# A two-layer graph network on one core: the order of value products and transposes on TensorE, and sigmoids written as tanh

## The diff under test

On TensorE `value` stands ahead of `transpose` in the period. The two edge sigmoids become `tanh(x/2)`, by `sigmoid(x) = (1 + tanh(x/2)) / 2`: the halves go into weights at setup, the addition of 1 into two VectorE operations that were plain products, and for the vector part of the scalars' output a row of ones in `m_dot` with a row of column sums in `out_dotv` is added, made by one matmul and one copy at setup; the `out_dotv` product is 96 columns wide instead of 64.

```diff
-    ("out_s", 128, 96), ("out_dotv", 96, 64), ("out_vs", 96, 96),
+    ("out_s", 128, 96), ("out_dotv", 97, 96), ("row_of_ones", 128, 97), ("out_vs", 96, 96),
...
+                pe.wait_ge(scaled, 1)
+                pe.matmul(psum[1][0:97, 0:CV], W("row_of_ones"), W("out_s")[:, CS:96], start=True, stop=True).then_inc(bias_ps, 1)
...
-                        ("out_s", "w2_s", 1.0), ("out_dotv", "w2_vv0", r3),
+                        ("out_s", "w2_s", 0.5), ("out_dotv", "w2_vv0", r3),
...
-                        ("av_dotv", r3), ("val_v_next", r2), ("val_v_prev", -r2),
+                        ("av_dotv", r3), ("val_v_sv", 0.5), ("val_v_vs", 0.5), ("val_v_next", r2 / 2), ("val_v_prev", -r2 / 2),
...
+                dve.wait_ge(bias_ps, 2)
+                dve.tensor_copy(W("out_dotv")[96:97, CS:96], psum[1][96:97, 0:CV])
...
-                            pe.matmul(o[:, t, 96:OUT0], m_dot[u][:, e], W("out_dotv"), start=False, stop=False, skip_group_check=True)
+                            pe.matmul(o[:, t, 96:192], m_dot[u][:, e], W("out_dotv"), start=False, stop=False, skip_group_check=True)
...
                         at(ATTEND, attend)
                         node(MESSAGE, node_transpose, 0)
+                        at(ATTEND, value)
                         at(MESSAGE, transpose)
-                        at(ATTEND, value)
                         node(MESSAGE, node_product, 0)
...
-                        nc.scalar.activation(m_s[u][64:128, :], E(u, 2)[64:128, :], ACT.Sigmoid).then_inc(s0["sig_sb"], 1)
+                        nc.scalar.activation(m_s[u][64:128, :], E(u, 2)[64:128, :], ACT.Tanh, scale=0.5).then_inc(s0["sig_sb"], 1)
...
-                        nc.scalar.activation(gate[u][0:96, :], E(u, 2)[0:96, :], ACT.Sigmoid).then_inc(s0["gate_sb"], 1)
+                        nc.scalar.activation(gate[u][0:96, :], E(u, 2)[0:96, :], ACT.Tanh, scale=0.5).then_inc(s0["gate_sb"], 1)
...
-                        v.tensor_tensor(m_s[u][0:64, :], m_s[u][64:128, :], ybc[u][64:128, 0, :], ALU.mult).then_inc(s0["ms_sb"], 1)
+                        v.scalar_tensor_tensor(m_s[u][0:64, :], m_s[u][64:128, :], 1.0, ybc[u][64:128, 0, :], ALU.add, ALU.mult).then_inc(s0["ms_sb"], 1)
...
-                        v.tensor_tensor(valv[u][:], valv[u][:], gate[u][0:96, :], ALU.mult).then_inc(s0["valv_sb"], 1)
+                        v.scalar_tensor_tensor(valv[u][:], gate[u][0:96, :], 1.0, valv[u][:], ALU.add, ALU.mult).then_inc(s0["valv_sb"], 1)
...
-                            last = v.tensor_tensor(m[u][:], valv[u][:], ybc[u][0:96, n, :], ALU.mult)
+                            last = v.tensor_tensor(m[u][0:96, :], valv[u][:], ybc[u][0:96, n, :], ALU.mult)
...
+                    for u in range(2):
+                        v.memset(m_dot[u][96:97, :], 1.0)
...
+    blk("row_of_ones")[64:, 96] = 1.0
...
-        blk("out_dotv")[c::3, :] = g0("Ws_vlin")[64:]
+        blk("out_dotv")[c:96:3, 0:64] = g0("Ws_vlin")[64:]
```

More of the change, by code:

```diff
@@ L435, in build @@
                 lv, gate, valv = two("lv", [P, GROUP]), two("gate", [100, GROUP]), two("valv", [96, GROUP])
-                m_s, m_vs, m_dot, m_next, m_prev = (two("m_" + n, [128 if n == "s" else 96, GROUP])
+                m_s, m_vs, m_dot, m_next, m_prev = (two("m_" + n, [{"s": 128, "dot": 97}.get(n, 96), GROUP])
                                                     for n in ("s", "vs", "dot", "next", "prev"))
```

## The computation

```python
m1_s, m1_v = _cg_tp(msg_s, msg_v, y0, y1, ...)
...
val_s = m1_s @ Ws_val
val_v = jnp.einsum('ecx,cd->edx', m1_v, Wv_val)
val_v = val_v * jax.nn.sigmoid(val_s @ Wg)[..., None]
val_s = jax.nn.sigmoid(val_s)
m2_s, m2_v = _cg_tp(val_s, val_v, y0, y1, w2_ss, w2_sv, w2_vs, w2_vv0, w2_vv1)
hs = (m2_s @ Ws_vlin).reshape(e, H, AS_)
hv = jnp.einsum('ecx,cd->edx', m2_v, Wv_vlin).reshape(e, H, AV, 3)
```

## Where the time went without the edit

| what | value |
|---|---|
| median of the runs | 2606.59 us |
| the profiled execution: its time, its span | 2607.23 us, 2605.4 us |
| busy over the whole span | PE 2258.5 us (87%), DVE 2087.0 (80%), ACT 1675.8 (64%), POOL 1571.2 (60%) |
| busy in 27.00 us of the first stage (from 727.00 to 754.00 us) | PE 24.62, DVE 24.32, ACT 21.94, POOL 16.83 us |
| mean granted TensorE clock from 20 to 1360 us | 0.97 of full speed |

### Profiler output for the unedited kernel

One profiled execution on the slowest core, in us unless ns is written; L12 is line 12 of the kernel. 1 busy time (PEld: TensorE's weight loads), 2 busy tenths in 40 slices (PEclk: granted clock), 3 DMA queues, 4 the chain that ended last, 5 costly groups with the idle time before them and its releaser, 6 DMA issues. The chain is left out here.

```text
span 2605.4 us, 51942 instructions
## 1 busy us (share of the span) xinstructions
PE 2258.5 (87%) x12618; PEld 1621.3 (62%) x12618; DVE 2087.0 (80%) x6508; ACT 1675.8 (64%) x3360; POOL 1571.2 (60%) x1374
## 2 busy tenths in 40 slices
PE   0898998999989989899899189999959999999993
PEld 0565665666655655666556178888856666666662
DVE  1788888898888988888888378888837888888883
ACT  0687787887788877888877156776643444444442
POOL 2565655656556556565564046666654878888884
PEclk9899999999999999999999599999979999999997
DMA  5555655555556555565556156677746566666671
GB/s 153 155 168 155 172 165 153 172 162 170 158 158 175 163 160 163 157 173 165 157 167 137 35 176 217 225 229 232 231 139 175 165 177 184 178 187 192 178 203 47
DMA packets 270565, 438.20 MB, mean 168 GB/s; under 512 B 90850, under 2 KB 106792, under 8 KB 270290
## 3 DMA queue, kind: packets, MB, share of 16 engines
q1 hardware_dynamic: 192818, 299.07, 39.0%
q0 software_dynamic: 48896, 73.00, 11.2%
q10 hardware_dynamic: 28800, 65.55, 7.0%
HBM read 280.26 MB, written 171.76 MB: 173 GB/s over the span
## 5 line engine op out<-in xcount | busy, mean ns | idle before, releaser
L573 POOL TENSOR_TENSOR r<-q,half 128x4 f32<-128x4 f32 x100 | 102.4, 1024 | 372.0 <-DVE q L947 372.0
L547 POOL DMA_INDIRECT xg<-in_x,sidx x208 | 235.6, 1132 | 101.8 <-issue 61.5
L1166 POOL DMA_INDIRECT x<-x1d,tidx x200 | 224.6, 1123 | 91.7 <-issue 70.7
L1507 POOL DMA_INDIRECT out_rows<-od,tidx x200 | 223.9, 1120 | 57.0 <-issue 56.7
L547 POOL DMA_INDIRECT xg<-in_x,didx x208 | 222.2, 1068 | 56.8 <-issue 56.8
L1494 POOL DMA_INDIRECT xg<-x,sidx x200 | 208.5, 1043 | 65.6 <-issue 60.1
L599 PE MATMUL banks<-r,w_sb 80*96 80x512 f32 (+1 forms) x500 | 243.1, 600 | 0.4 <-DVE p_s L813 0.4
L743 ACT ACTIVATE x1n<-xn,shift,r 128x160 f32<-128x160 f32 x400 | 175.4, 509 | 60.7 <-ACT outn L775 32.8
L1636 ACT ACTIVATE agg<-banks 128x192 f32<-128x192 f32 x200 | 66.2, 331 | 189.4 <-PE banks L1586 189.4
L612 PE MATMUL banks<-id_sb,z 128*96 128x128 f32 (+1 forms) x600 | 93.0, 316 | 106.1 <-DVE h_sb L894 53.2
L775 ACT ACTIVATE outn<-un,shift,r 128x160 f32<-128x160 f32 x400 | 174.6, 513 | 0.0
(11 more groups left out here) (234 smaller groups left out, 7277.5 us busy)
## 6 DMA issues: line engine op xcount, KB each, us to landing
ybc<-edge_rows SPq DMA_DIRECT2D x250, 192.0 KB, 5.2
xn<-in_x SPq DMA_DIRECT2D x100, 320.0 KB, 3.8
x<-x1n ACTq DMA_DIRECT2D x100, 320.0 KB, 3.5
out_rows<-outn ACTq DMA_DIRECT2D x100, 320.0 KB, 2.2
ybc<-edge_rows SPq DMA_DIRECT2D x100, 256.0 KB, 4.3
dline<-dst_line SPq DMA_DIRECT2D x100, 256.0 KB
self_rows<-selfo SPq DMA_DIRECT2D x50, 384.0 KB, 2.4
selfo<-self_rows SPq DMA_DIRECT2D x50, 384.0 KB, 5.7
```

The costliest lines, as they stand in the source:

```text
L547: pool.indirect_dma_start(out=xg[u][:, side * TG + t, :], out_offset=None, in_=x, in_offset=bass.IndirectOffsetOnAxis(ap=idx[:, t:t + 1], ...
L1166: pool.indirect_dma_start(out=x1, in_=x1d[u][:, t, :], in_offset=None, out_offset=bass.IndirectOffsetOnAxis(ap=tidx[u][:, t:t + 1], axis=0 ...
L1507: pool.indirect_dma_start(out=out, in_=od[u][:, t, :], in_offset=None, out_offset=bass.IndirectOffsetOnAxis(ap=tidx[u][:, t:t + 1], axis=0 ...
```

## A guess before measuring

With TensorE's gap filled, VectorE was taken to bind: 1.03 + 0.70 - 0.1 = 1.6 us a group, less 0.1 for new waits, 1.5 us x 50 groups = 75 us, giving 2532 us, range 2500 to 2580.

## Measured

Change in run time: -3.1%.

The changed kernel takes 2524.77 us (median of four runs, 2524.1 to 2527.1) against 2606.57 us: a ratio of 0.9688, 95% interval 0.9672 to 0.9705, so 82 us less. All of it lies in the first stage. The last addition `h_sb` of that stage starts at 1445.9 us before and at 1364.0 us after, 81.9 us earlier, and from the first to the last of the 50 groups one step takes (1445.9 - 122.5) / 49 = 27.01 us before and (1364.0 - 119.8) / 49 = 25.39 us after.

The account below looks back on a forecast made before the run.

Parts of the forecast that it names:

- VectorE's two waits: First stage: VectorE's waits for the gates, 1.03 us a group, and of p_vs for TensorE, 0.70 us, both go.
- VectorE binds: First stage: with value first, TensorE's period could fall to some 24.7 us a group, and VectorE then sets the time.
- Silu and tanh share a table: ScalarE ahead of the node gates: the 1.28 us table load forced by the sigmoids goes; four chances in five.
- Which part wins what: First stage: should the table loads stay, only 0.6 us a group is won, 30 us, giving 2577 us.
- the two waits of VectorE are independent: First stage, VectorE: savings on the gates' wait and that of p_vs simply add, 1.03 + 0.70 us a group.
- The fused operations cost 0.1 us a group: VectorE: two fused operations replace plain ones, by the neighbours 742 against 683 ns, 0.1 us a group more.
- Transposes later by 0.3 us a group: TensorE: behind 2.6 us of value products, transposes and all behind them come 0.3 us later, 15 us, giving 2622 us.

## Afterwards

### Why the prediction was right, and which steps missed

The main cause: the kernel became 82 us faster because the value products, 2.6 us a group, now fill the time in which TensorE waited for VectorE to free its banks, and no longer stand between that and all that VectorE and ScalarE take from TensorE later in the group. Moving that one line alone won 58 us (2547.88 against 2605.49 us); by an estimate from the groups of the trace 27 of these are TensorE's clock, which had fallen behind that wait in 16 of the groups, 1.67 us each time, and no longer fell. The tanh alone won nothing (2605.78 us), and on top of the new order it won the other 23 us (2547.88 to 2524.77 us).

**The total was right.** Forecast was 2532 us (2500 to 2580) by 1.5 us a group times 50; measured were 2524.77 us and 1.62 us a group. The sum was made of VectorE's two waits, 1.03 us a group for the node gates and 0.70 us for the product that `p_vs` takes, and these two did go: from 19.0 to 2.2 us and from 12.9 to 0.0 us between 500 and 1000 us. That the figure came so near is in part luck: the sum had no term for TensorE's clock, and held its cost only because the groups with a slow clock had made these waits longer (1.5 us each ahead of `p_vs` in six such groups, 9.1 of the 12.9 us).

**VectorE binds: right.** In the changed kernel, a further VectorE product of 0.68 us in each group cost 27 us in all (2551.94 us); a further TensorE product of 0.86 us cost some 4 us (2528.87 us), although TensorE was busy 481.61 us of 500 in the changed kernel and VectorE 467.64. Filling TensorE's pause of 2.3 us a group would have been worth 116 us if TensorE alone were the limit; 1.6 us a group came of it, as VectorE then set the time.

**Silu and tanh share a table: right.** The first stage's 198 loads ahead of sigmoids and node gates became one. The Trainium skill, in "ScalarE: Activation LUTs", section "Table sets: the hidden batching unit", says to group functions by set, not by function; the trace agrees, as a tanh between two silus brings no load here and a sigmoid brought two.

**Which part wins what: wrong.** The prediction tied the wait for the gates, all 1.03 us, to the table load, and gave the order without the load 0.6 us a group, 2577 us. The order alone gave 2547.88 us. Between 500 and 1000 us 7.0 of the 19.0 us of that wait went with the order, as ScalarE had been late for another reason: it waited for TensorE's gate product, 26.2 us over the run, and with the order alone that was 0.9 us.

**TensorE's clock: put at nothing.** In the kernel before, the transposes took 2.2 to 2.8 us instead of 1.50 in 6 of 18 groups from 507 to 998 us, and a group with such transposes took 28.61 us where its like at full clock took 26.94: a mean of 0.56 us a group. With value ahead of the transposes no group is slow. At full clock the order alone is worth some 0.65 us a group (26.74 to 26.09 us), close to the 0.6 of the prediction, though not by the wait of `p_vs` alone. The clock also hid what the tanh does alone: at full clock it is worth some 0.34 us a group (26.74 to 26.40), but 10 of 18 groups were slow with it, and the mean of all stayed at 27.3 us. At full clock the two parts nearly add up, 0.65 + 0.34 = 0.99 us against 1.10 for both (26.74 to 25.64).

**That the two waits of VectorE are independent: wrong in every second group.** VectorE's `h_sb` frees the banks; TensorE then works without a pause through transposes, value, node product and message products up to the one that `p_vs` waits for; VectorE from there on to its next `h_sb`. Where this loop sets the time, what VectorE saves ahead of `p_vs` it waits there: in every second group, at full clock, the tanh alone took the wait for the gates from 0.65 us to nothing, that of `p_vs` rose from 0.4 to 0.9, and the group took 26.54 us as before.

**The fused operations cost 0.1 us a group: wrong.** They cost nothing that shows. The two operations took 687 ns as plain products and 687 and 686 ns fused. The neighbour that served as the measure, a product and maximum of 742 ns, has a scalar that is read from each partition instead of a constant.

**Transposes later by 0.3 us a group, the way to a slower kernel: it did not come.** Value ends about as `h_sb` frees the banks: the transposes start 0.10 us after it in one group and 0.34 us in the next, before the change 0.09 and 0.28, and TensorE's wait there is 0.4 us in 500.

What stays open: why TensorE's clock fell behind some of these waits and not behind others of the same length, and why more often with the tanh alone. The share of the clock is an estimate, as no run held the clock fixed, and with the tanh alone no two neighbouring groups from 179 us on both kept the full clock.

### What to carry to other kernels

Two waits of one in-order engine add up only if no loop through another engine runs across both; else what is saved at the first is waited at the second, and the row to look for is the one whose idle time rises. Follow the loop from the event that frees a buffer, and move work that does not need that event ahead of it: 2.6 us of ready products moved there won 58 us, while taking 197 table loads off ScalarE won nothing by itself. Before adding up what two parts of a change win, compare single groups at the same granted clock: here a pause of TensorE cost more than its length, and the clock hid 0.34 us a group that the second part had won. To learn which of two nearly full engines binds, give each of them one operation more.

### What the runs showed of the hardware

- A table load costs ScalarE little more than its own length here. Timeline of ScalarE before:

```profile
728.38 1.75 ACT L743 ACTIVATE x1n<-xn,shift,r 128x160 f32<-128x160 f32 x4 [0.57 <-DVE shift L917]
730.15 1.28 ACT L765 ACT_TABLE_LOAD   x1
731.45 0.55 ACT L765 ACTIVATE gates<-banks 128x192 f32<-128x192 f32 x2
```

  From the end of `x1n` (730.13) to the start of the gates it is 1.32 us. "ScalarE: Activation LUTs" of the Trainium skill, section "What ACT_TABLE_LOAD costs", has 1283 ns for the load, which the trace shows too, and a drain of some 1380 ns with it, 2.66 us for a switch; in this place the trace shows no room for the drain, and the measurement decides.
- TensorE's clock fell behind some of its pauses. Timeline of TensorE before; the mean granted clock from 740 to 760 us is 0.91:

```profile
750.87 2.26 PE L612 MATMUL banks<-id_sb,z 128*128 128x128 f32 x12 [2.38 <-issue]
752.93 1.92 PE L599 MATMUL banks<-p_vs,w_sb 96*96 96x512 f32 x2
```

  The same transposes took 1.50 us and the same pair of products 1.02 us one group earlier (at 724.33 and 725.67 us, behind a pause of 2.17 us); at 1.92 us the pair ran near the lower of the two levels, 1.2 GHz. With pauses of 2.1 to 2.4 us ahead of all transposes, 6 of 18 groups were slow in the kernel before (507 to 998 us) and 10 of 18 with the tanh alone (508 to 1000 us), at some 1.6 us each; with no pause ahead of the transposes none was, and the granted clock was 1.00 from 500 to 1000 us.
